# The last low sums of a phase signal by half, with three of six cosine matmuls in front of them

## The edit

The first half of a phase's last low sum gets a semaphore of its own, `y_first`, and ScalarE's copy of the first half waits for that; the second half's copy waits for the last low matmul as before. At the last slot of a phase, if the slot three ahead is a convolution's, its first three cosine matmuls are issued between the two low sums, and the other three behind them. The matmuls are the same ones, and all other orders stay.

```diff
--- before.py
+++ after.py
@@ -245,6 +245,7 @@
         lo_pool = sem("lo_pool")
         hi_summed = sem("hi_summed")
         item_done = sem("item_done")
+        y_first = sem("y_first")
         y_read = by_half("y_read")
         stage_full = by_half("stage_full")
         stage_read = by_half("stage_read")
@@ -344,12 +345,13 @@
 
         @block.tensor
         def _(pe):
-            def cosines(s):
+            def cosines(s, portion=slice(0, 6)):
+
                 q, (f, g) = s % NT, phase(s)
                 c = cos_item(s)
                 i = plan.cos_index[f, g] % 2
                 hi, lo = ht_hi[i], ht_lo[i]
-                if c >= 2:
+                if c >= 2 and portion.start == 0:
                     pe.wait_ge(ew_done, c - 1)
                 cols = slice(q * P, (q + 1) * P)
                 products = [(lo, hi), (hi, lo), (hi, hi)]
@@ -357,13 +359,14 @@
                     order = [(p, h) for h in range(2) for p in products]
                 else:
                     order = [(p, h) for p in products for h in range(2)]
-                for (sta, mov), h in order:
+                for (sta, mov), h in order[portion]:
                     if q == 0 and (sta, mov) == products[0]:
                         pe.wait_ge(stage_read[h], stage_nth["tr", (f, g)] + 1)
                     part = slice(h * HALF, (h + 1) * HALF)
                     mm = nc.tensor.matmul(gram[:, c % 2, part], sta[:, cols], mov[:, part],
                                           start=(sta is lo), stop=(sta is hi and mov is hi))
-                mm.then_inc(cos_done, 1)
+                if portion.stop == 6:
+                    mm.then_inc(cos_done, 1)
 
             def sum_high(s):
                 q, p = s % NT, s // NT
@@ -392,6 +395,8 @@
                     part = slice(h * HALF, (h + 1) * HALF)
                     mm = nc.tensor.matmul(ysum[:, part], sta_hi[p % 2][:, q * P:(q + 1) * P],
                                           mov_lo[:, s % RING_LO, part], start=False, stop=(q == NT - 1))
+                    if h == 0 and q == NT - 1:
+                        mm.then_inc(y_first, 1)
                 mm.then_inc(item_done, 1)
 
             def product(name, key, operand, ready):
@@ -415,9 +420,16 @@
                     sum_high(s)
                     if s % NT > 0:
                         sum_low(s - 1)
-                    if s % NT == NT - 1:
-                        sum_low(s)
-                if 0 <= s + COS_AHEAD < SLOTS and is_cos(s + COS_AHEAD):
+                ahead = 0 <= s + COS_AHEAD < SLOTS and is_cos(s + COS_AHEAD)
+                if 0 <= s < SLOTS and s % NT == NT - 1:
+
+
+                    if ahead:
+                        cosines(s + COS_AHEAD, slice(0, 3))
+                    sum_low(s)
+                    if ahead:
+                        cosines(s + COS_AHEAD, slice(3, 6))
+                elif ahead:
                     cosines(s + COS_AHEAD)
                 for g in plan.due("O_out", s):
                     product("O_out", g, lambda t, cols: yt[:, cols], (y_read, plan.pos[3, g] + 1))
@@ -663,8 +675,11 @@
                     p = plan.pos[f, g]
                     if p > 0:
                         act.wait_ge(stage_full[1], yt_user(p) + 1)
-                    act.wait_ge(item_done, NT * (p + 1))
                     for h, _, cols in HALVES:
+                        if h == 0:
+                            act.wait_ge(y_first, p + 1)
+                        else:
+                            act.wait_ge(item_done, NT * (p + 1))
                         nc.scalar.activation(yt[:, cols], ysum[:, cols], ACT.Relu if f in (1, 2) else ACT.Copy)\
                             .then_inc(y_read[h], 1)
                 for g in plan.due("B_root", s):
```

## The computation

```python
# h: layernorm and relu of x
sum_neighbors = jnp.einsum('bid,bij->bjd', h, adj) / degree
x = x + relu(concat([h, sum_neighbors]) @ W.T + b)
h = relu(layernorm(x))
for W, b in layers:                       # three of them
    h = h @ W + b
    nh = h / jnp.maximum(jnp.linalg.norm(h, axis=-1, keepdims=True), EPS)
    cos = jnp.einsum('bij,bkj->bik', nh, nh)
    h = jnp.einsum('bpq,bqc->bpc', adj * cos, h)      # then relu, except in the last
x = x + h
```

## The kernel as it stood

| | |
|---|---|
| median of 3 executions | 856.03 us (854.97 to 862.48) |
| the profiled execution, its own time | 851.99 us |
| span of the profile | 850.2 us |
| mean granted TensorE clock | 0.978 |
| TensorE matmul busy | 763.0 us (90%) |
| GpSimd busy | 575.1 us (68%) |
| VectorE busy | 550.2 us (65%) |
| ScalarE busy | 489.8 us (58%) |
| chain that ended last | PE 44%; ACT 15%; POOL 15%; DVE 14%; issue 9% |

### Its profile

How to read it: one execution, slowest core, us unless ns; L and a number is a source line. 1 busy time by engine, 2 the same in 40 slices (tenths; PEclk the granted TensorE clock), 3 DMA queues, 4 the chain that set the end, 5 groups by cost and what they waited for, 6 DMA issues and landing times.

```text
span 850.2 us, 11329 instructions
## 1 busy us (share of the span) xinstructions
PE 763.0 (90%) x3712; PEld 624.9 (74%) x3712; DVE 550.2 (65%) x1092; ACT 489.8 (58%) x1081; POOL 575.1 (68%) x452
## 2 busy tenths in 40 slices
PE   4657889998899999998899999998899999999996
PEld 4546767786777777877677787776777787787775
DVE  5465556667777656565878765576777765665563
ACT  6445546575684565566667554457568456555462
POOL 1104479882747788895474879887174778889895
PEclk9889999999999999999999999999999999999999
DMA  9960200004443260001543450000454220000001
GB/s 353 410 232 1 74 1 2 1 1 149 166 156 100 99 222 2 1 1 53 205 142 121 150 195 28 1 1 1 148 186 138 100 100 25 1 1 2 1 0 50
DMA packets 34251, 76.89 MB, mean 90 GB/s; under 512 B 1296, under 2 KB 17680, under 8 KB 34192
## 3 DMA queue, kind: packets, MB, share of 16 engines
q1 hardware_dynamic: 34192, 76.16, 25.5%
HBM read 71.96 MB, written 4.19 MB: 90 GB/s over the span
## 4 chain that ended last, share of the span: by engine, by line
PE 44%; ACT 15%; POOL 15%; DVE 14%; issue 9%; DMA 2%; POOLq 0%; ACTq 0%; DVEq 0%
PE gram L364 16%; PE ysum L384 13%; POOL mov_lo L736 13%; PE stage L407 8%; PE ysum L393 6%; ACT squares L698 5%; DVE ew L457 5%; ACT mov_hi L618 3%; ACT val L635 3%; POOL sta_lo L748 3%; PE stage L409 2%; ACT ht_hi L686 2%; DVE pair L488 2%; DVE mov_lo L466 1%; DMA adj_sb<-in_adj 1%
## 5 line engine op out<-in xcount | busy, mean ns | idle before, releaser
L736 POOL TENSOR_TENSOR mov_lo<-ew,mov_hi 128x512 fp32r<-128x512 f32 x384 | 490.3, 1306 | 225.4 <-ACT mov_hi L618 212.1
L618 ACT ACTIVATE mov_hi<-ew 128x1024 fp32r<-128x1024 f32 x192 | 202.8, 1058 | 272.9 <-DVE ew L457 242.4
L457 DVE SCALAR_TENSOR_TENSOR ew<-gram,rnorm,adjt_sb 128x1024 f32<-128x1024 f32 x192 | 244.3, 1279 | 154.9 <-PE gram L364 138.6
L384 PE MATMUL ysum<-mov_hi,sta_hi 128*128 128x512 f32 x512 | 173.6, 410 | 25.6 <-ACT yt L668 13.0
L393 PE MATMUL ysum<-mov_lo,sta_hi 128*128 128x512 f32 x512 | 163.3, 399 | 24.3 <-POOL mov_lo L736 18.5
L384 PE MATMUL ysum<-mov_hi,sta_lo 128*128 128x512 f32 x512 | 164.8, 393 | 0.0
L393 PEld LDWEIGHTS ysum<-mov_lo,sta_hi 128*128 128x128 f32 x512 | 96.0, 188 | 58.1 <-POOL mov_lo L736 32.0
L384 PEld LDWEIGHTS ysum<-mov_hi,sta_hi 128*128 128x128 f32 x512 | 90.8, 190 | 47.8 <-issue 24.4
L364 PE MATMUL gram<-ht_hi,ht_lo 128*128 128x512 f32 x384 | 123.8, 394 | 1.5 <-DVE ew L457 1.5
L364 PE MATMUL gram<-ht_lo,ht_hi 128*128 128x512 f32 x384 | 123.8, 394 | 0.0
L364 PE MATMUL gram<-ht_hi 128*128 128x512 f32 x384 | 123.6, 393 | 0.0
(11 more groups left out here) (43 smaller groups left out, 617.7 us busy)
## 6 DMA issues: line engine op xcount, KB each, us to landing
adj_sb<-in_adj SPq DMA_DIRECT2D x32, 1024.0 KB, 6.0
adjt_sb<-in_adj_t SPq DMA_DIRECT2D x32, 1024.0 KB, 5.1
x_sb<-in_x SPq DMA_DIRECT2D x8, 512.0 KB, 5.3
out<-x_sb SPq DMA_DIRECT2D x8, 512.0 KB, 3.2
cst<-in_consts SPq DMA_DIRECT2D x1, 640.0 KB, 4.9
```

Of the source, the lines that this page charges most:

```text
L384: mm = nc.tensor.matmul(ysum[:, part], sta[:, q * P:(q + 1) * P], mov_hi[:, s % RING_HI, part], start=(q == 0 and sta is hi), stop=False)
L457: nc.vector.scalar_tensor_tensor(out=ew[:, c % RING_EW, :], in0=gram[:, c % 2, :], scalar=rnorm[plan.cos_index[f, g] % 4][:, q:q + 1], in1 ...
L618: nc.scalar.activation(mov_hi[:, s % RING_HI, :], src, ACT.Copy).then_inc(hi_done, 1)
L736: nc.gpsimd.tensor_tensor(mov_lo[:, s % RING_LO, cols], ew[:, c % RING_EW, cols], mov_hi[:, s % RING_HI, cols].bitcast(F32), ALU.subtract)\
```

## Measured

Run time went down by 1.3%.

The changed kernel takes 843.01 us (median of 4 runs, 842.20 to 844.32); the kernel before takes 855.50 us beside it (median of 4, 850.63 to 862.48). The ratio is 0.9865, with a 95% interval of 0.9824 to 0.9905. The two profiled executions lie closer together: 851.99 and 843.22 us, 8.8 us apart, with spans of 850.2 and 841.4 us. One later execution of the kernel before, at 865.05 us, fell in the slower of two states, and the ratios leave it out.

What follows compares the result with a forecast made beforehand. TensorE, busy 90% of the span, was taken to bound the stretches touched. Ten ends' 6.8 us, graph sums' 1.2 us and the last copy's 0.5 us made 8.5 us before losses: 848 us, range 843 to 854.

Steps and rivals of the forecast that it cites:

- The main cause: Ten phase ends ahead of a convolution: three cosines fill TensorE's wait for GpSimd's low part, 0.68 us each, 6.8 us.
- It takes both parts: ScalarE's copy at phase ends: the first half's early signal gets it done in time though six cosines no longer cover it.
- The gain stays: Product, norms, rounding and low parts after a phase end: started by TensorE's order, expected to move forward, keeping the gain.
- Three ends gain nothing: Three phase ends where ScalarE rounds a late tile first: the copy already holds the next high sum, so nothing gained.
- The graph sums and the end: Copy's first half goes early by 0.5 to 0.8 us ahead of four graph sums, 1.2 us kept; last copy 0.5 us.
- The slower way: Cosines delay low sums where no low part is late; copies 0.45 us later at 24 ends: 867 us; over 1% slower: 0.03.

## Review

### Why the prediction was right, and where it wasn't

The forecast was 848 us (from 856.03 us and a sum of 8.5 us before losses), in a range of 843 to 854 us. The measured time was 843.01 us, at the range's lower edge: 12.5 us less than before where 8 to 8.5 us were forecast. The ratio of 0.9865 is a gain of over 1%, to which I gave 0.42, less than the 0.55 for within 1%. The reason was right and its largest term nearly exact, but that the total lies in the range is in part luck: the two traces differ by 8.8 us only, one loss was not foreseen, and the rest of the difference between the medians goes with the clock.

- **The main cause.** At ten of the phase ends ahead of a convolution TensorE lost about 1.1 us in front of the last low matmul (that is, the last product of a phase with the low part of the moving operand), because it waited for GpSimd to make that part. Three cosine matmuls issued ahead of the last low sums fill some 0.65 us of that hole, and the next phase starts that much sooner. I said 0.68 us each, 6.8 us in all; the trace shows 0.62 to 0.68 us each and 6.5 us in all (256.0 us for these ten phases before, 249.5 us after). This is three quarters of the 8.8 us between the two traces.
- **It takes both parts.** I said that a signal behind the first half of the last low sum lets ScalarE's copy keep up with three cosines instead of six. With the order alone these ten phases gained only 3.1 us, and the kernel's ratio was 0.9985 (0.9956 to 1.0014); with the signal alone they gained nothing (256.1 us), and with both 6.5 us. When the copy waits for both halves, the next high sum starts 1.34 us behind the last low matmul; with the signal it is 1.03 us, which the last low matmul and three cosines fill.
- **The gain stays.** I expected the chain of product, norms, rounding and low parts to move forward with TensorE's order. It did: GpSimd's low part is still awaited at each of these ends, for 0.3 to 0.5 us, and the 25.9 us per phase became 25.2 us in the last four of them, one behind the other.
- **Three ends gain nothing.** I said so of those where ScalarE rounds a late tile ahead of the copy; they took 26.03 to 26.06 us before and after.
- **The graph sums and the end.** I gave four ends ahead of a graph sum 1.2 us and the last copy 0.5 us. The last copy was worth 1.0 us (27.2 us to 26.2 us), since not only the copy's first half but also half of the output product went ahead of the last low matmul. Ahead of the graph sums three ends gained and not four. A stretch of four phases that holds two graph sums takes some 94.4 us before, put together from undisturbed phases of different graphs (26.87 + 21.67 + 27.56 + 18.31), and 94.13 us after: 0.3 us, three times, 0.9 us in all. Its first phase gained 0.96 us (26.87 to 25.91 us), but two later ones grew, from 21.67 to 22.12 us and from 18.31 to 18.54 us; all three do the same with the signal alone.
- **A loss left out.** The first convolution's phase grew from 39.3 to 40.1 us. It did so in three other runs with cosines in front (40.1, 40.2 and 40.4 us) and not with the signal alone (39.3 us), so it comes from the order. The time goes in the phase's first four high matmuls. They wait for GpSimd's low part of the stationary operand (`sta_lo`) in any case, so cosines issued earlier only make the hole ahead of them longer. These are the first of the four and what follows them, before and then after:

```profile
77.58 0.47 PE L384 MATMUL ysum<-mov_hi,sta_hi 128*128 128x512 f32 x1 [3.05 <-POOL sta_lo L748]
...
78.57 0.98 PE L364 MATMUL gram<-ht_hi,ht_lo 128*128 128x512 f32 x2
```

```profile
77.61 0.77 PE L387 MATMUL ysum<-mov_hi,sta_hi 128*128 128x512 f32 x1 [3.75 <-POOL sta_lo L763]
...
79.45 1.05 PE L366 MATMUL gram<-ht_hi,ht_lo 128*128 128x512 f32 x2
```

The four took 78.57 - 77.58 = 0.99 us and now take 79.45 - 77.61 = 1.84 us, as the granted clock from 76 to 78.5 us is 1.00 before and 0.50 after. They run at the lower clock in all five traces with cosines in front, behind holes of 3.73 to 4.19 us, and in none of the three without, behind 3.05 to 3.07 us. That the longer hole lowers the clock is argued from this; no run changed the hole alone.

- **The slower way.** It needed copies that end 0.45 us later at all 24 ends ahead of a convolution. None of the thirteen phases above got longer by more than 0.03 us with both parts. With all six cosines in front, where the high sums do wait for the copy, the ten phases took 250.9 us, 1.4 us more than with three; the kernel took 846.06 us (844.03 us with three, with executions that overlap), still less than before.
- **The sum of the parts.** Ten phases, graph sums, the end and the loss make 6.5 + 0.9 + 1.0 - 0.8 = 7.6 us. Most of what is left of the 8.8 us is chance: the three stretches with graph sums took 2.1 us less as they ran, not 0.9 us, since long waits of VectorE and drops of the clock (last section) fell on other phases in the two traces.
- **Why the medians say more than the traces.** The medians differ by 12.5 us, and by 9.7 us when both ran again (844.03 against 853.77 us), the traces by 8.8 us. The kernel before scatters more, from 850.2 to 865.1 us over its two later sets, and it goes with TensorE's mean granted clock: 0.979 in the run of 851.0 us, 0.966 in those of 861.3 and 865.1 us. The profiled execution (851.99 us, clock 0.978) was one of its better ones, as the mean of these 31 runs is 0.973 and that of the ten of the changed kernel 0.976. Where the mean clock was 0.976 to 0.979, the kernel before took 850.9 us (mean of 7 executions), the signal alone 848.2 us (3) and the changed kernel 843.0 us (6): 2.7 and 7.9 us less, near the 2.8 and 8.8 us of the traces. That the difference in clock makes up the rest is argued from this, not shown: no run held the clock alone, and why the early signal goes with a higher clock is open.

### What to carry to other kernels

Where an engine in order waits for another's last part, put work that is ready ahead of the wait, and no more of it than the hole is long; then look at what that work had been covering behind the wait, and shorten it too, here by a signal per half. At these places the order without the signal was worth half, and the signal without the order nothing. Do it only where the hole ends what follows: ahead of the first convolution, where the next sum waited for another engine anyway, the earlier work only lengthened the later hole. And price such a change from the distance of starts at one place, times the places where that wait truly ends last: three of thirteen look-alike ends had another engine behind them and gave nothing.

### What the runs showed of the hardware

**A tiny VectorE instruction waited for a whole row of GpSimd's.** The product of two 128x8 SBUF tensors takes 0.17 us at best, 1.0 us at the median, and once 4.09 us in the kernel before and 4.79 us in the changed one. In the kernel before, each of its 27 executions of over 0.5 us ended 0.02 to 0.03 us behind the end of a GpSimd instruction, and all ten of under 0.25 us began while GpSimd was idle. The longest ended within 0.02 us of the end of a row of seven GpSimd instructions that follow each other, in both kernels. Before, GpSimd and then VectorE:

```profile
564.95 8.74 POOL L736 TENSOR_TENSOR mov_lo<-ew,mov_hi 128x512 fp32r<-128x512 f32 x7
```

```profile
569.40 0.19 DVE L486 RECIPROCAL rec<-pair 128x8 f32<-128x8 f32 x1
569.62 4.09 DVE L488 SCALAR_TENSOR_TENSOR pair<-rec,var 128x8 f32<-128x8 f32 x1
573.75 0.17 DVE L492 TENSOR_REDUCE half<-pair 128x8 f32<-128x16 f32 x1
```

And after:

```profile
363.00 8.78 POOL L751 TENSOR_TENSOR mov_lo<-ew,mov_hi 128x512 fp32r<-128x512 f32 x7
```

```profile
367.01 4.79 DVE L500 SCALAR_TENSOR_TENSOR pair<-rec,var 128x8 f32<-128x8 f32 x1
```

564.95 + 8.74 = 573.69 and 569.62 + 4.09 = 573.71; 363.00 + 8.78 = 371.78 and 367.01 + 4.79 = 371.80. The one-input instructions on either side take 0.17 to 0.20 us, and with the product made from one input it takes 203 to 206 ns at all 40 places, though at 29 of them GpSimd was busy when it began. The phase with the long wait was 2.6 us longer than its like in the kernel before (29.48 and 26.87 us) and 4.0 us in the changed one (29.87 and 25.91 us), where the granted clock was also at 0.50 from 375.9 to 379.2 us. The Trainium skill ("SBUF — State Buffer", Who interferes with whom) says that a VectorE instruction with two SBUF inputs contends with a GpSimd instruction that reads SBUF, and one with at most one SBUF input, outside its two-port modes, does not; the runs agree. In its section "SBUF: two separate sides" it also has whichever of the two starts first keep the shared port pair for one whole instruction, while the other engine blocks. GpSimd's instructions in this row take 1.25 us each, and the wait ran past the ends of three of them, so here the measurement decides: between two GpSimd instructions that follow each other the waiting one may not get in.

**TensorE's clock fell behind two short holes, and not in every execution.** In windows of the same stretch (columns: PE, PE's loads, DVE, ACT and POOL busy; then the granted clock, the share of DMA, and GB/s) the kernel before ran at half the clock, the lower of its two levels (1.2 of 2.4 GHz), and the changed one did not. Before, then after:

```profile
393.00:396.00 3.00, 1.37 (x5) 0.91 (x6) 1.82 (x1) 1.61 (x3) 0.73 (x1) 1.00 0.12 10
396.00:399.00 3.00, 3.00 (x16) 2.93 (x15) 1.23 (x1) 2.58 (x6) 1.89 (x2) 0.51 0.83 328
```

```profile
393.00:396.00 3.00, 1.32 (x6) 0.79 (x5) 2.84 (x2) 1.74 (x5) 2.67 (x2) 1.00 0.00 0
396.00:399.00 3.00, 2.77 (x19) 2.25 (x19) 1.82 (x2) 2.74 (x6) 0.51 (x1) 1.00 0.30 76
```

Ahead of this TensorE had waited 1.69 us for GpSimd and 0.84 us for the copy; in the changed kernel it was 1.68 and 0.23 us. Here are TensorE's rows before the change, the 16 products taking 3.54 us where after it they take 1.95 us:

```profile
393.79 0.51 PE L393 MATMUL ysum<-mov_lo,sta_hi 128*128 128x512 f32 x1 [1.69 <-POOL mov_lo L736]
395.13 0.47 PE L384 MATMUL ysum<-mov_hi,sta_hi 128*128 128x512 f32 x1 [0.84 <-ACT yt L668]
...
396.16 3.54 PE L407 MATMUL stage<-cst,yt 128*128 128x128 f32 x16
```

Such a drop lengthened its phase by about 1.2 us (22.83 us against 21.67 us for the same phase of another graph, without one). From 130 us on, one at the very end of each left aside, the trace before has four of them and the one after has two. The mean clock over runs was 0.981 with the signal alone (7 runs), 0.971 with the order alone (12 runs), 0.976 with both (10 runs) and 0.973 before (31 runs). So the early signal goes with fewer drops, and this fits its median gain of 6.2 us where its trace shows 2.8 us. The Trainium skill ("TensorE: Matmul & The Clock Gate", Part 1: The HAM clock gate) says that the clock follows how busy the array has been and that the number of slow matmuls varies from run to run of one kernel; the runs agree, with 0.966 to 0.979 for the one kernel before. Which hole drops it in a given run these traces can't tell: the same two holes stood at the like end of another graph (1.67 and 0.84 us, at 194.46 and 195.79 us), and the 16 products behind them took 1.95 us, at the full clock.
